# One DMA transpose a chunk in place of TensorE and ScalarE, ahead of an output projection

## What was changed

`oT` leaves TensorE and ScalarE and its PSUM slot leaves `T_ORDER`. SP issues one transposing DMA a chunk, `OSB` to `OT`, behind the residual load of the same chunk in program order. `wo(i)` waits for that DMA's semaphore, and VectorE's division into a buffer of `OSB` waits until the transposing DMA has read it.

```diff
@@ order of the PSUM slots
     T_ORDER += [("kq", _i + 2)] if _i + 2 < NO else []
-    T_ORDER += [("oT", _i)]
     T_ORDER += [("qfT", 2 * _i + 2)] if _i + 1 < NO else []
@@ SP, in the loop over chunks
                 if i >= 3:
                     eng.wait_ge(s["x1"], i - 2)
                 eng.dma_start(xr[i % 3], d["xres"][128 * i:128 * (i + 1), :]).then_inc(s["xr%d" % (i % 3)], 16)
+
+                eng.wait_ge(s["p"], p_o(i, 1) + 1)
+                if i >= 2:
+                    eng.wait_ge(s["p_ps"], p_wo(i - 2) + 1)
+                eng.dma_start_transpose(OT[i % 2].rearrange("p (k t) -> p k t", t=128),
+                                        OSB[:, 1024 * (i % 2):1024 * (i % 2 + 1)]).then_inc(s["oT%d" % (i % 2)], 16)
@@ TensorE
-            def oT(i):
-                t = tuse("oT", i).bitcast(BF16)
-                eng.wait_ge(s["p"], p_o(i, 1) + 1)
-                for k in range(8):
-                    ins = eng.transpose(t[:, 128 * k:128 * (k + 1)], OSB[:, 1024 * (i % 2) + 128 * k:1024 * (i % 2) + 128 * (k + 1)],
-                                        ident[:])
-                ins.then_inc(s["t_ps"], 1)
-
             def wo(i, w):
                 n = p_wo(i)
                 if w == 0:
                     eng.wait_ge(s["p"], n - 1)
-                    eng.wait_ge(s["t"], T_AT["oT", i] + 1)
+                    eng.wait_ge(s["oT%d" % (i % 2)], 16 * (i // 2 + 1))
...
-                oT(i)
@@ ScalarE
-            def oT(i):
-                t = tuse("oT", i).bitcast(BF16)
-                if i >= 2:
-                    eng.wait_ge(s["p_ps"], p_wo(i - 2) + 1)
-                eng.copy(OT[i % 2], t).then_inc(s["t"], 1)
...
-                oT(i)
@@ VectorE, in the loop over chunks
                 if i >= 2:
                     residual(i - 2)
+                if i >= 2:
+                    eng.wait_ge(s["oT%d" % (i % 2)], 16 * (i // 2))
                 for half in range(2):
                     divide(pp[p_o(i, half) % 2], 128, OSB[:, 1024 * (i % 2) + 512 * half:1024 * (i % 2) + 512 * (half + 1)],
                            p_o(i, half))
```

More of the change, by code:

```diff
@@ L79 @@
         "w2 g_ps g bo xb var2 std2 rstd2 y st0 st1 m0 wk0 wk1 wk2 wk3 wq0 wq1 wq2 wq3 wv0 wv1 wv2 wv3 "
-        "x0 x1b x2 x3 x4 x5 xr0 xr1 xr2 w1").split()
+        "x0 x1b x2 x3 x4 x5 xr0 xr1 xr2 w1 oT0 oT1").split()
 def build_nc():
```

## The computation

```python
# linear attention with quadratic features, then LayerNorm, a one-expert FFN, LayerNorm
att = where(mask, einsum('bhik,bhjk->bhij', qb, kb), 0)
o = einsum('bhij,bhjv->bhiv', att, vb) + einsum('bhik,bhkv->bhiv', qb, state)
o = o / (z + EPS_Z)                       # z: the normalizer of each row and head
y = o.reshape(Bh, Th, H * HD) @ Wo.T      # the projection that the change feeds
x = layernorm(x + y)                      # then the FFN of the expert chosen per sequence
```

## Baseline

| | |
|---|---|
| time, median of 3 runs (lowest to highest) | 711.96 us (703.93 to 718.5) |
| the profiled execution | 705.64 us, span of its slowest core 703.9 us |
| output stage | about 218 to 402 us |
| share of the span busy: TensorE, VectorE, ScalarE, GpSimd | 88%, 49%, 46%, 21% |
| 345 to 395 us: TensorE, VectorE, ScalarE busy of 50 us | 40.38, 32.31, 31.89 us |
| the same stretch: busy share of the 16 DMA engines | 0.71 |

### Its profile

The page is one execution under the profiler, slowest core; times in us unless marked ns, Lnnn a source line. Parts: engine busy times, 40 slices in busy tenths (PEclk is TensorE's granted clock), DMA queues, the critical chain, the costliest instruction groups (busy, mean ns, idle before and its releaser), DMA issues.

```text
span 703.8 us, 12795 instructions; the slowest of 8 cores (684.5 to 703.9 us)
## 1 busy us (share of the span) xinstructions
PE 617.3 (88%) x4343; PEld 320.7 (46%) x4411; DVE 342.4 (49%) x772; ACT 320.5 (46%) x490; POOL 150.3 (21%) x203
## 2 busy tenths in 40 slices
PE   1599999999977986788788799998999899989992
PEld 0255555555535654445445345443544354434441
DVE  4188766888888656577666510043004400360026
ACT  0133334655544674567668374224513452353123
POOL 4000100222122332554554300022001300130011
PEclk9999999999995998999999899999999999999997
DMA  8943592232021011786766900001001100020002
GB/s 140 182 80 51 74 151 48 47 45 32 1 90 32 2 31 31 149 155 119 118 122 123 159 22 1 0 31 60 2 0 61 61 0 1 31 90 1 1 30 119
DMA packets 16254, 43.85 MB, mean 62 GB/s; under 512 B 2736, under 2 KB 2752, under 8 KB 15808
## 3 DMA queue, kind: packets, MB, share of 16 engines
q0 software_dynamic: 9136, 23.09, 22.1%
q1 hardware_dynamic: 7056, 19.96, 8.4%
HBM read 57.71 MB, written 8.39 MB: 94 GB/s over the span
## 4 chain that ended last, share of the span: by engine, by line
PE 65%; ACT 9%; DVE 7%; issue 6%; DVEq 5%; DMA 3%; another core or an unknown queue 3%; SPq 1%; ACTq 0%
PE p L609 16%; PE p L350 15%; PE p L595 12%; PE p L340 6%; PE p L466 3%; DMA cf<-bp 3%; ACT qfT L693 3%; DVEq L1119 3%; PE p L365 2%; PE p L621 2%; ACT att L700 2%; DVE st L1120 1%; PE p L418 1%; PE p L448 1%
## 5 line engine op out<-in xcount | busy, mean ns | idle before, releaser
L350 PE MATMUL p<-wproj 128*128 128x512 bf16 x494 | 117.2, 385 | 10.3 <-DMA wproj<-wv 9.3
L595 PE MATMUL p<-x1T,wproj 128*128 128x512 bf16 x500 | 111.2, 379 | 7.0 <-ACT wo_h L789 6.3
L609 PE MATMUL p<-wo_h,pre 128*128 128x512 bf16 x501 | 110.1, 379 | 1.5 <-issue 1.1
L292 POOL TENSOR_TENSOR feat<-vx,wproj 128x1024 f32<-128x1024 bf16 x16 | 34.2, 2146 | 268.5 <-DVE st L1125 268.5
L1100 DVE RECIPROCAL st<-st 128x1 f32<-128x1 f32 x16 | 2.6, 164 | 166.7 <-ACT st L807 166.7
L350 PEld LDWEIGHTS p<-wproj 128*128 128x128 bf16 x512 | 50.2, 99 | 69.6 <-issue 14.2
L595 PEld LDWEIGHTS p<-x1T,wproj 128*128 128x128 bf16 x512 | 49.8, 98 | 67.7 <-issue 8.2
L609 PEld LDWEIGHTS p<-wo_h,pre 128*128 128x128 bf16 x512 | 50.1, 98 | 60.4 <-issue 0.9
L639 ACT CAST vx<-p 128x512 bf16<-128x512 f32 x64 | 37.4, 587 | 81.0 <-PE p L350 81.0
L239 POOL TENSOR_SCALAR_AFFINE_SELECT att<-att 128x512 bf16<-128x512 bf16 x64 | 44.6, 719 | 94.1 <-ACT att L700 94.0
L789 ACT ACTIVATE wo_h<-p,cf 128x512 bf16<-128x512 f32 x64 | 42.6, 687 | 45.1 <-PE p L595 45.1
(11 more groups left out here) (174 smaller groups left out, 811.7 us busy)
## 6 DMA issues: line engine op xcount, KB each, us to landing
xr<-xres SPq DMA_DIRECT2D x16, 512.0 KB
out<-qfT SPq DMA_DIRECT2D x16, 512.0 KB, 2.8
wproj<-xo POOLq DMA_DIRECT2D x16, 256.0 KB, 5.1
wproj<-xw POOLq DMA_DIRECT2D x16, 256.0 KB, 3.8
wproj<-wv POOLq DMA_DIRECT2D x4, 512.0 KB, 16.7
wo_h<-wo POOLq DMA_DIRECT2D x1, 2048.0 KB, 20.1
xn<-wo POOLq DMA_DIRECT2D x2, 1024.0 KB, 16.5
pre<-wk SPq DMA_DIRECT2D x4, 256.0 KB, 4.6
```

Of the source, the lines that this page charges most:

```text
L350: ins = eng.matmul(vb[n % 3], x[:, 128 * k:128 * (k + 1)], wv3[:, k, 512 * w:512 * (w + 1)], start=(k == 0), stop=(k == 7))
L595: ins = eng.matmul(g, W1E[:, 2048 * k + 128 * ft:2048 * k + 128 * (ft + 1)], x1t3[:, k, :], start=(k == 0), stop=(k == 7))
L609: ins = eng.matmul(g, W2E[:, 1024 * f + 128 * dt:1024 * f + 128 * (dt + 1)], HSB[:, 512 * f:512 * (f + 1)], start=(f == 0), stop=(f == 15))
```

## Timing with the edit

New time over old: 1.026, so slower.

The changed kernel took 725.79 us (median of 5 runs, fastest 724.22), the kernel before in the same comparison 707.43 us. The ratio is 1.026, 95% interval 1.022 to 1.031: slower, by about 18 us. In one of the five executions (781.14 us) the cores of one die stood at a lower granted clock, 0.84 to 0.85 of full speed against 0.92 to 0.95; ratios and intervals leave such executions out, medians include them. The profiled execution took 724.22 us, and the span of its slowest core was 722.1 us.

What follows compares the result with a forecast made beforehand. The prediction took a ring through four engines, turning once a chunk in 10.64 us, as the output stage's bound. +17 us over 14 turns and +8 us at the end, together +25 on about 710, gave 735 us, range 698 to 780.

Steps and rivals of the forecast that it cites:

- longer turns: Output stage: one turn per chunk of a ring through four engines, 10.64 us between divisions; forecast 11.8 us, +17 us over 14.
- the DMA would not hide: Output stage: SP issues the transpose about 4.1 us after its data are ready, then it takes 4 to 14 us.
- a chunk's projection feeds the one two chunks later: Output stage: projection of chunk i feeds chunk i+2's; two turns cannot be shorter than 10.5 + 4.1 us + DMA time.
- the DMA takes about 9 us in every chunk: Output stage: transposing DMA's time X, between 4 and 14 us, most likely 9; then a turn is 1.2 us longer.
- the last chunk would start 8 us later: End of the output stage: nothing covers the DMA, so the last projection starts near 404 instead of 395.48, +8 us.
- a hidden DMA would save 1 us a turn: Output stage: eight TensorE transposes and a 1.00 us ScalarE copy leave the ring, 14 us less over the steady turns.
- the 4 us for which the sum gave 12 us less than before: Strongest opposite case: DMA near 4 us, ring 9.3 us at most, 14 us less, 3 given back at the end: 698 us.
- a ring: Output stage: a loop through four engines turning once a chunk, 10.64 us between two divisions, taken as the bound.

## Afterwards

### Why the prediction came out right, and which of its terms did not

The forecast was 735 us (698 to 780), the time before plus 17 us of longer turns and 8 us at the last chunk; the change took 725.8 us, 18.4 us more than before. The direction and the wait are the ones forecast. That the total came near is in part luck: the turns cost about half of what was summed, and the last chunk more.

The main cause is that TensorE waits for the transposed chunk to land, 37.5 us in all on the slowest core, and the DMA lands late for two reasons that add up: the bulk weight loads in flight beside it (the gathers and plain loads of the FFN's weights and bias that run in the same stage), and its place on SP. Four measurements separate them, as the difference of the kernel with the DMA to the kernel with the old transpose under the same loads:

| transposing DMA | bulk weight loads in place | left out |
|---|---|---|
| behind the residual load (the change) | +18.4 us (725.79 against 707.43) | +4.0 us (693.08 against 689.04) |
| ahead of it | +7.4 us (716.24 against 708.86) | -5.2 us (683.82 against 689.04) |

The bulk weight loads of the same stage cost the DMA version 13 to 14 us more than they cost the old one. The place on SP, behind a load that waits for the LayerNorm of three chunks back, costs 9 to 11 us. With both gone, the kernel is 5 us faster than its base. The 4.0 us lie within the noise, as executions of 690.25 to 697.23 us overlap those of 686.83 to 691.2. The 5.2 us join two comparisons, in which the kernel before took 708.6 and 708.9 us. The two causes, 9 us and more each, are clear.

- **That the DMA would not hide.** Right: those 37.5 us came in four waits.
- **That a chunk's projection feeds the one two chunks later, so that two turns take at least 10.5 us of work, 4.1 us until SP issues the DMA, and the DMA's own time.** Borne out in shape: near the end the path of the slowest core runs through the transposes issued at 360.18, 379.90 and 402.96 us, every second chunk, and those between do not stand on it. From the landing at 366.72 to the issue at 379.90 went 13.2 us, against 14.6 summed.
- **That the DMA takes about 9 us in every chunk, which makes each turn 1.2 us longer, +17 us over 14 turns.** This term was mis-sized: the medians of the eight cores lost 8.6 us from chunk 0 to 15. There is no typical duration: without bulk loads the DMA landed 2.8 us after its issue when it went ahead of the residual load, and 4.4 to 4.9 us behind it; with them, on the slowest core's path, it took 6.5 us twice and 12 and 26 us in two other places. With 6.5 us, two turns took 19.7 us, or 9.9 each, less than the 10.64 before. The cost is lumped in the two long ones. From chunk 5 to 7, where gathers of the first weight and the bias broadcast are in flight, the median core lost 8.1 us, and the three slowest 11 to 16 us, where their DMA took 22 to 26 us; elsewhere the turns got shorter on one die (77 to 79 us against 80 to 82 us from chunk 7 to 15) and longer on the other (83 to 91 against 70 to 77). With the old transpose put back for chunks 5, 6, 7 and 15 alone the kernel took 706.9 us, level with before.
- **That the last chunk would start 8 us later.** Right in kind, 11.0 us by the median core. The DMA shared the engines with two 1 MB pieces of the FFN's output weight. When these were held back until it had landed, the path through it shrank from 12.0 to 4.6 us, and the time by 6.1 us in the medians. SP also reached it 2.5 instead of 5.9 us after the division, since two GpSimd additions behind those loads moved too, beside which a VectorE operation of the LayerNorm had taken 3.58 us instead of 0.16. What either is worth by itself was not measured.
- **The clock, which the sum left out.** In and after the long stall TensorE's granted clock stood at 0.50 of full speed, its lower level of 1.2 GHz. Without the bulk loads, the sixteen products of the last projection took 6.26 us after a wait of 4.14 us with the DMA, and 3.61 us after one of 0.52 us with the old transpose: 2.65 us more. With the bulk loads the end shows no such loss: they took 6.55 us before the change, after a wait of 3.66 us, and 5.10 us after it. Over the whole stage the recorded products of the odd chunks took 38.3 instead of 32.8 us.
- **That a hidden DMA would save 1 us a turn, 14 us in all.** Too much: with no bulk loads and the DMA issued ahead of the residual load, it was 5.2 us, and in the profiled executions the median core gained 2.2 us from chunk 0 to the FFN (151.3 against 153.5). With the DMA behind the residual load it landed in 4.4 to 4.9 us, near the 4 us for which the sum gave 12 us less than before, and no gain showed. So most of the transposes' time on TensorE and ScalarE seems not to have ended the turn; no run shows where it was hidden.

A duration for the transpose was at hand, and would not have helped. The Trainium skill, "VectorE: DVE Perf Modes", section "The three transpose paths", gives 1309 ns for one 128x128 bf16 block by DMA; eight of them one after another are an estimate of 10.5 us, and here eight in one DMA landed in 2.8 us, so the measurement decides. The Trainium skill, "DMA: Bandwidth & Descriptors", section "Issuing engines are not separate DMA queues", says that DMAs from SP and from GpSimd end up on the same 16 engines and interleave. The traces agree: the last transpose, issued from SP, took 12.0 us beside the loads that GpSimd had issued and 4.6 us without them.

What stays open: which of the gathers, the bias broadcast and the second transpose made the 26 us stall was not separated. With the DMA ahead of the residual load the broadcast also went out 1.3 to 1.5 us behind a transpose, among the same gathers, on two cores where that transpose stood on the path and took 9.9 and 12.0 us; so these neighbours alone do not make the long stall. Nor is it shown what slows what. The packet time of GpSimd's queue, which carries the gathers, did not grow over the span (22.1% of 703.8 us before, 21.3% of 722.1 us after, 156 and 154 us). Issuing the DMA first and also holding the output weight back was not tried.

### What to carry to other kernels

A DMA that replaces work on a compute engine has to be timed where it will run: look up what else is in flight on the DMA engines at each of its issues, and what its queue waits for ahead of it. Here 2.8 us alone became 4.6 behind a 512 KB load and 6.5 to 26 us among bulk loads, and a ring with room for 6.5 us had none for 12 and more. Order the queue so that what the next stage needs goes ahead of prefetches, and keep the last one, which nothing covers, clear of loads that could come later.

### What was not expected of the hardware

The sixteen transposes moved 4.2 MB in 16,900 packets, nearly all under 512 B, while the kernel before moved 43.85 MB in 16,254. The packet time of their queue rose from 8.4% of a 703.8 us span to 14.2% of 722.1 us, that is by 43.4 us on each of the 16 engines, or 2.7 us for each transpose if all of it is theirs. Without the bulk loads, and with the DMA ahead of the residual load, the same difference is 24.3 us (12.1% of 682.1 us against 8.5% of 685.1 us), or 1.5 us each: beside other traffic the packets of that queue themselves take longer. Between 285 and 300 us the busy share rose from 0.90 to 1.26 and the rate fell from 172 to 102 GB/s. At one issue in that stretch SP itself was held for 16.7 us, where issuing a transpose otherwise took 1.2 to 2.5 us on that core.
